# Four graph layers with layer norm: two nodes to a partition, other section and fold orders, a halved last product

## The chip, the cores and the metric

The kernel runs on one core of a Trainium2 chip. The metric is the device time of one execution in microseconds (us). Before the change it is 255.64 us, the median of 3 runs (255.56 to 255.88).

## The reference

The inputs are x (16 graphs, 512 nodes, 64 features), adj (16, 512, 512), and small weights. Each of four layers is `x = layernorm(x + f(x, adj))`, in fp32, with the norm over the 64 features and without scale or shift:

- mean: adj divided by its row sums (at least 1), times x
- linear: (adj x) W1^T
- Chebyshev of order 4: with d = rowsum^(-1/2) and L = I - d adj d, the sum over k = 0 to 3 of T_k(L) x W2_k, plus a bias. The kernel writes it with powers of d adj d, so it needs three products with adj, one behind the other
- conv: adj (x W3), plus a bias

Six products with adj for each graph, each of them 512x512 by 512x64.

## The kernel before

**Pairs and layout.** Two graphs make a pair q, 0 to 7. A product of a pair has the state (128 partitions of nodes, 64 features) as the loaded operand and streams `at`, the transposed adjacency, so that the 64 features of the one graph come out on partitions 0 to 63 and those of the other on 64 to 127, with the 512 nodes along the free axis, in a PSUM bank `pt` (two of them). It takes 16 matmuls of 512 columns (L457), over four chunks c of nodes, for each c both graphs g. ACT copies `pt` to `pt_sb` (two buffers, L574). A *fold* brings the result back to nodes on partitions, in one of six PSUM banks (`ring`): four transposes for the mean, CHEB0 and CHEB1 steps and for the Chebyshev sum (L464), or a multiplication with a block matrix of the weight, wide (8 matmuls, L478) or narrow (L473, only where all folds of the section are LINEAR or CONV). The CHEB0 fold also transposes x/d (L488). Node n lies on partition n // 4, in place n % 4 (`p t`).

**Turning.** adj is needed transposed. Each graph is four jobs (chunk c each). For the first 32 jobs (graphs 0 to 7) TensorE makes four 128x128 transposes (L415, L427) that read `a_rows` with a step of 4 elements (`c:nodes:tiles`), and ACT (L566) or DVE (L668) copies the bank to `at`. From job 32 (`EARLY`) on the graphs are loaded in blocks of 32 x 128, and DVE turns a job by one 32x32-block transpose (L678), also with a step of 4.

**Between fold and next product.** For a layer's end: DVE adds the residual (L722, for the mean L697 to L704, for the Chebyshev sum L716 too), ACT squares (L600), DVE sums (L727), POOL takes the root by a power (L855), DVE scales (L735) and, after the linear layer, also makes z = x d (L740). POOL adds biases (L875) and makes x/d (L862). After CHEB0 and CHEB1 DVE scales the result (L745). `mix` (L516, L520) sums the four Chebyshev terms from stacked copies by ACT (L589), and ACT copies the sum (L596).

**Order.** Every engine's order is written out by hand from the list `SECTIONS`: a section has one or two products, all of them first, then the mixes, then the folds in `fold_order` (CHEB2 last). DVE does the section's residuals, then one turn, the sums of squares, two turns, the scalings, and the remaining turns (`JOBS_IN`). Before the sections stand three mean products with eight turned jobs behind each, and then the fold (`FIRST`). SP issues all loads and stores, one DMA for two graphs of x or out, one for a graph of adj (two for graphs 0 and 1, four for the blocked ones); three buffers `a_rows` hold graphs in turn. The last section is one product, CONV of pair 7, and all that follows it is in line.

Of the kernel before, what the change touches and what calls it, by code (L numbers as in the profile page):

```python
# [10 lines left out]
SLOTS = 4  # L11
# [3 lines left out]
RING = 6  # L15

# [4 lines left out]

FIRST = [(MEAN, 0), (MEAN, 1), (MEAN, 2)]
SECTIONS = [
    [(MEAN, 3), (LINEAR, 0)], [(LINEAR, 1), (LINEAR, 2)],
    [(LINEAR, 3), (CHEB0, 0)], [(CHEB0, 1), (CHEB0, 2)],
    [(CHEB0, 3), (CHEB1, 0)], [(CHEB1, 1), (CHEB1, 2)],
    [(CHEB2, 0), (CHEB1, 3)], [(CHEB2, 1), (CHEB2, 2)],
    [(CHEB2, 3), (CONV, 0)], [(CONV, 1), (MEAN, 4)],
    [(CONV, 2), (MEAN, 5)], [(CONV, 3), (MEAN, 6)],
    [(MEAN, 7), (LINEAR, 4)], [(LINEAR, 5), (LINEAR, 6)],  # L30
    [(LINEAR, 7), (CHEB0, 4)], [(CHEB0, 5), (CHEB0, 6)],
    [(CHEB0, 7), (CHEB1, 4)], [(CHEB1, 5), (CHEB1, 6)],
    [(CHEB2, 4), (CHEB1, 7)], [(CHEB2, 5), (CHEB2, 6)],
    [(CHEB2, 7), (CONV, 4)], [(CONV, 5), (CONV, 6)], [(CONV, 7)],
]
PRODUCTS = FIRST + [step for section in SECTIONS for step in section]


def fold_order(section):

    return [step for step in section if step[0] != CHEB2] + [step for step in section if step[0] == CHEB2]


FOLDED = FIRST + [step for section in SECTIONS for step in fold_order(section)]
# [3 lines left out]
POWER_STEPS = [step for step in PRODUCTS if step[0] in (CHEB0, CHEB1)]  # L48
LINEAR_STEPS = [step for step in PRODUCTS if step[0] == LINEAR]
# [4 lines left out]
for section in SECTIONS:  # L54
    STACKED += [step for step in section if step[0] == CHEB2]
    for step in section:
        STACKED += [step] if step[0] in (CHEB0, CHEB1) else []
        STACKED += [("x", step[1])] if step[0] == CHEB0 else []
# [3 lines left out]
EARLY = 32  # L62
JOBS_IN = [0, 0, 2, 6, 6, 6, 4, 0, 2, 3, 3] + [0] * 12
JOBS = [list(range(EARLY + sum(JOBS_IN[:k]), EARLY + sum(JOBS_IN[:k + 1]))) for k in range(len(SECTIONS))]
# [3 lines left out]
def uses_in(section):  # L68

    uses = [("mix", q) for s, q in section if s == CHEB2]  # L70
    for step in fold_order(section):
        uses += [("x", step[1])] if step[0] == CHEB0 else []
        uses += [("sum", step[1]) if step[0] == CHEB2 else step]
    return uses


USES = [("job", job) for job in range(16)] + [(MEAN, 0)]
USES += [("job", job) for job in range(16, 24)] + [("w1", 0), (MEAN, 1)]
USES += [("job", job) for job in range(24, EARLY)] + [(MEAN, 2)]
for section in SECTIONS:  # L80
    USES += uses_in(section)


def resnorm_kernel(nc, x, adj, w1, w2, b2, w3, b3, out):
# [9 lines left out]
    a_view = adj.rearrange("b (p t) m -> b p t m", p=P)  # L94
# [4 lines left out]
    a_blocks = adj.rearrange("b (i r t) (j m) -> b j r t i m", i=groups, r=group, m=P)  # L99
    x_view = x.rearrange("(q g) (p t) f -> q p g (t f)", g=2, p=P)  # L100
    out_view = out.rearrange("(q g) (p t) f -> q p g (t f)", g=2, p=P)

    ctx = ExitStack()
    with ctx:  # L104
# [22 lines left out]
        pt_sb = [sb(f"pt_sb{k}", [P, nodes]) for k in range(2)]  # L127
# [21 lines left out]
        w1_rows = sb("w1_rows", [feat, wide])  # L149
        w1_sb = sb("w1_sb", [P, feat])  # L150
        w2_sb = sb("w2_sb", [P, 4, feat])
# [3 lines left out]
        w_power = sb("w_power", [P, 4, feat])  # L155
        w_sum = sb("w_sum", [P, 8])

        w_tmp = z[SLOTS - 1]

# [75 lines left out]

        def load_count(b):

            return sum(16 * (1 if n * tiles < EARLY else groups) for n in range(b % A_BUFS, b + 1, A_BUFS))
# [4 lines left out]
        def pt_of(s, q):  # L243
            return PRODUCTS.index((s, q)) % 2

        def by_dve(job):
            return job >= EARLY or job % rows in (2, 5)
# [696 lines left out]
```

## Time and profile before

| | us |
|---|---|
| median of 3 runs | 255.64 |
| profiled execution | 255.54 |
| its span | 253.6 |
| TensorE busy | 241.3 (95%) |
| VectorE (DVE) busy | 156.0 (62%) |
| GpSimd (POOL) busy | 107.4 (42%) |
| ScalarE (ACT) busy | 103.3 (41%) |
| mean granted TensorE clock | 0.992 |

Busy time is the union of an engine's instructions. The chain of waits is followed back from the last instruction, at each step to what released it. Line numbers are those of the kernel before.

### The profile page before, as it was taken

The page shows a single profiled execution, that of the slowest core. Times are in us where ns is not written, and L with a number is a line of the kernel's source. Part 1 is how long each engine was busy: PE and PEld are TensorE (multiplying, and loading weights), DVE is VectorE, ACT ScalarE, POOL GpSimd, SP SyncE. Part 2 cuts the span into 40 slices and gives each one's busy share as a digit, 9 for nine tenths or more (in the row PEclk, how much of TensorE's full clock was granted, in tenths as well). Part 3 has the DMA queues.
Part 4 walks back from the last instruction along what each step waited for, and adds up shares of the span by engine and source line. Part 5 has one row for each costly group of instructions (what it writes and reads, how often), then busy time and mean ns, then how long its engine had stood idle before and what let it go on. Part 6 is the DMA issues. An engine that isn't in the chain of part 4 may idle for free.

```text
span 253.6 us, 3546 instructions
## 1 busy us (share of the span) xinstructions
PE 241.3 (95%) x1329; PEld 111.1 (44%) x1329; DVE 156.0 (62%) x256; ACT 103.3 (41%) x178; POOL 107.4 (42%) x97
## 2 busy tenths in 40 slices
PE   7899999999999999999999999999999999999970
PEld 6765673454444243333444344444434333334430
DVE  0436786767858998956969996667402205066462
ACT  2443574331575461543312222324557435333130
POOL 1420489299730000408256357699500002253752
PEclk9999999999999999999999999999999999999996
DMA  6999799300107999900010111000000000000112
GB/s 231 398 365 352 234 179 215 58 3 1 41 0 163 209 207 215 162 0 0 0 44 1 41 41 44 0 0 3 0 0 1 3 0 0 0 3 0 41 44 83
DMA packets 22960, 21.46 MB, mean 85 GB/s; under 512 B 1056, under 2 KB 21600, under 8 KB 22176
## 3 DMA queue, kind: packets, MB, share of 16 engines
q1 hardware_dynamic: 22688, 20.98, 32.8%
q0 software_dynamic: 256, 0.26, 0.3%
q8 instruction: 11, 0.18, 0.3%
q14 instruction: 5, 0.04, 0.1%
HBM read 19.14 MB, written 2.10 MB: 84 GB/s over the span
## 4 chain that ended last, share of the span: by engine, by line
PE 89%; ACT 4%; issue 2%; DMA 2%; POOL 1%; DVE 1%; POOLq 1%
PE pt L457 65%; PE ring L464 5%; PE ring L415 4%; PE ring L478 4%; PE ring L520 3%; PE ring L516 3%; PE ring L473 2%; PE ring L427 2%; PE ring L488 2%; DMA a_rows<-in_adj_dram 2%; ACT at L566 1%; POOL rstd L855 1%; ACT pt_sb L596 1%; ACT pt_sb L574 1%; POOLq L104 1%
## 5 line engine op out<-in xcount | busy, mean ns | idle before, releaser
L855 POOL TENSOR_TENSOR rstd<-var_eps,minus_half 128x8 f32<-128x8 f32 x32 | 52.2, 1644 | 125.1 <-DVE var_eps L727 125.1
L457 PE MATMUL pt<-at,z 128*64 128x512 f32 x384 | 85.4, 595 | 0.0
L457 PE MATMUL pt<-at,xf 128*64 128x512 f32 x256 | 57.5, 594 | 0.0
L574 ACT ACTIVATE pt_sb<-pt 128x512 f32<-128x512 f32 x40 | 23.9, 596 | 76.6 <-PE pt L457 76.4
L457 PEld LDWEIGHTS pt<-at,z 128*64 128x64 f32 x384 | 26.5, 137 | 50.0 <-issue 50.0
L735 DVE TENSOR_TENSOR xf<-y,rstd 128x512 f32<-128x512 f32 x32 | 25.8, 806 | 26.2 <-POOL rstd L855 26.2
L600 ACT ACTIVATE square<-y 128x512 f32<-128x512 f32 x32 | 20.2, 631 | 39.2 <-DVE y L722 26.9
L678 DVE STREAM_TRANSPOSE at<-a_rows 128x512 f32<-128x512 f32 x32 | 34.0, 1109 | 0.0
L457 PEld LDWEIGHTS pt<-at,xf 128*64 128x64 f32 x256 | 18.0, 137 | 32.1 <-issue 31.8
L457 PE MATMUL pt<-at,centred 128*64 128x512 f32 x128 | 29.1, 595 | 2.0 <-ACT at L566 1.5
L745 DVE TENSOR_TENSOR z<-ring,inv_sum 128x512 f32<-128x512 f32 x16 | 10.8, 688 | 30.6 <-PE ring L464 30.5
L727 DVE TENSOR_REDUCE var_eps<-square 128x8 f32<-128x520 f32 x32 | 21.6, 688 | 2.2 <-ACT square L600 1.4
L464 PE MATMUL ring<-ident,pt_sb 128*128 128x128 f32 x128 | 19.7, 279 | 0.7
L464 PEld LDWEIGHTS ring<-ident,pt_sb 128*128 128x128 f32 x128 | 14.2, 141 | 8.6 <-issue 6.5
L457 PEld LDWEIGHTS pt<-at,centred 128*64 128x64 f32 x128 | 9.6, 137 | 17.6 <-issue 17.6
L566 ACT ACTIVATE at<-ring 128x512 f32<-128x512 f32 x24 | 12.9, 597 | 8.3 <-PE ring L427 6.6
L589 ACT ACTIVATE last_two<-pt 64x512 f32<-64x512 f32 x16 | 9.5, 591 | 10.7 <-PE pt L457 10.5
L847 POOL TENSOR_TENSOR d<-rowsum,minus_half 128x8 f32<-128x8 f32 x8 | 13.1, 1642 | 0.0
L415 PEld LDWEIGHTS ring<-ident,a_rows 128*128 128x128 f32 x96 | 11.8, 209 | 2.4 <-issue 2.4
L415 PE MATMUL ring<-ident,a_rows 128*128 128x128 f32 x96 | 12.3, 287 | 0.0
L875 POOL TENSOR_TENSOR z<-xf,b_sb 128x512 f32<-128x512 f32 x8 | 10.2, 1277 | 4.6 <-DVE xf L735 4.6
L478 PEld LDWEIGHTS ring<-fold,pt_sb 128*128 128x128 f32 x72 | 8.7, 191 | 6.4 <-issue 5.7
(73 smaller groups left out, 215.2 us busy)
## 6 DMA issues: line engine op xcount, KB each, us to landing
a_rows<-in_adj_dram SPq DMA_DIRECT2D x32, 256.0 KB, 6.7
a_rows<-in_adj_dram SPq DMA_DIRECT2D x6, 1024.0 KB, 7.6
a_rows<-in_adj_dram SPq DMA_DIRECT2D x4, 512.0 KB, 5.6
centred<-in_x_dram SPq DMA_DIRECT2D x8, 256.0 KB, 7.1
out_dram<-xf SPq DMA_DIRECT2D x8, 256.0 KB, 2.1
w_sb<-in_L_gnn_weight_dram POOLq DMA_DIRECT2D x2, 64.0 KB, 6.3
b_sb<-in_L_gnn_bias_dram POOLq DMA_DIRECT2D x2, 32.0 KB, 6.5
w_rows<-in_L_gnn_W_dram POOLq DMA_DIRECT2D x2, 16.0 KB, 5.4
```

The source lines that it names most:

```text
L415: last = nc.tensor.transpose(bank_of(use)[:, t * P:(t + 1) * P], a_rows[b % A_BUFS][:, t, c:nodes:tiles], ident[:, :])
L457: last = nc.tensor.matmul(pt[n % 2][g * feat:(g + 1) * feat, :], source[:, g * tiles + c, :], at[q % AT_SLOTS][:, g, c, :], start=(c == 0) ...
L464: last = nc.tensor.transpose(to[:, t * P:(t + 1) * P], pt_sb[pt_of(s, q)][:, t * P:(t + 1) * P], ident[:, :])
L478: last = nc.tensor.matmul(to[:, t * P:(t + 1) * P], rows_t[:, t * P:(t + 1) * P], matrix[:, :], start=(t == 0), stop=(t == tiles - 1), ski ...
L566: nc.scalar.activation(at[q % AT_SLOTS][:, g, c, :], bank_of(use)[:, :], ACT.Copy)\
L574: nc.scalar.activation(pt_sb[n % 2][:, :], pt[n % 2][:, :], ACT.Copy).then_inc(pt_copied, 1)
L600: nc.scalar.activation(square[q % 2][:, :, 0:feat], y[q % 2][:, :, :], ACT.Square, scale=feat ** -0.5).then_inc(squared, 1)
L678: nc.vector.transpose(at[q % AT_SLOTS][:, g, c, :].rearrange("p (k r) -> p k r", r=group), blocks[:, :, c:P:tiles]).then_inc(at_by_dve, 1)
L727: nc.vector.tensor_reduce(cols_of(var_eps, q), square[q % 2][:, :, :], AX.X, ALU.add)\
L735: nc.vector.tensor_tensor(xf[k][:, :, :], y[q % 2][:, :, :], by_row(rstd, q), ALU.mult)\
L847: nc.gpsimd.tensor_tensor(cols_of(d, q), cols_of(rowsum, q), minus_half[:, :], ALU.pow)\
L855: nc.gpsimd.tensor_tensor(cols_of(rstd, q), cols_of(var_eps, q), minus_half[:, :], ALU.pow)\
```

## The change

- **Layout.** Node n lies now on partition (n mod 256) // 2, in place 2 (n // 256) + n mod 2: two neighbouring nodes share a partition. Transposes read with a step of 2 elements (`block_of`). DMAs of x and out move 512 B runs (1 KB before), those of unblocked graphs 4 KB runs (8 KB before), and x and out take one DMA for a graph or two for a blocked graph. Blocked graphs hold blocks in another order; in the DVE transpose the pattern has one index more.
- **Eighth graph.** `EARLY` is 28: DVE turns graph 7 (jobs 28 to 31), before add_mean(2). 512 B block loads start with graph 7.
- **Start.** 4 filler transposes instead of 10 before graph 1; the copies left to DVE are jobs 5 and 7, then 0 and 2 of each eight; the fold of a mean product stands behind three turned jobs instead of eight; a mean product waits for each chunk of its second graph instead of for all; the w1 transpose comes earlier and the preparation of the weights later. place_weights stands behind the first ACT copy of the sections. Some weight buffers lie in z, and `pt_sb` has three buffers (`ROWS_T`).
- **Sections.** Products and folds have lists of their own. The sections with the last CHEB0 and the CHEB1 products hold three products; 20 sections instead of 23. LINEAR 0 comes before MEAN 3, CHEB0 0 before LINEAR 3. The fold of CHEB0 4 goes to the following section.
- **Last product.** CONV 7 is made in halves of 256 columns; copy, fold, residual, square, sum, root, scaling and store follow in halves. Its stores are four, two issued by SP, two by ACT.

```diff
+ROWS_T = 3
 SECTIONS = [
-    [(MEAN, 3), (LINEAR, 0)], [(LINEAR, 1), (LINEAR, 2)],
-    [(LINEAR, 3), (CHEB0, 0)], [(CHEB0, 1), (CHEB0, 2)],
-    [(CHEB0, 3), (CHEB1, 0)], [(CHEB1, 1), (CHEB1, 2)],
-    [(CHEB2, 0), (CHEB1, 3)], [(CHEB2, 1), (CHEB2, 2)],
...
+    ([(LINEAR, 0), (MEAN, 3)], [[(LINEAR, 0), (MEAN, 3)]]),
+    ([(LINEAR, 1), (LINEAR, 2)], [[(LINEAR, 1), (LINEAR, 2)]]),
+    ([(CHEB0, 0), (LINEAR, 3)], [[(CHEB0, 0), (LINEAR, 3)]]),
+    ([(CHEB0, 1), (CHEB0, 2)], [[(CHEB0, 1), (CHEB0, 2)]]),
+    ([(CHEB0, 3), (CHEB1, 0), (CHEB1, 1)], [[(CHEB0, 3), (CHEB1, 0), (CHEB1, 1)]]),
+    ([(CHEB1, 2), (CHEB2, 0), (CHEB1, 3)], [[(CHEB1, 2), (CHEB1, 3), (CHEB2, 0)]]),
+    ([(CHEB2, 1), (CHEB2, 2)], [[(CHEB2, 1), (CHEB2, 2)]]),
+    ([(CHEB2, 3), (CONV, 0)], [[(CONV, 0), (CHEB2, 3)]]),
...
+    ([(LINEAR, 7), (CHEB0, 4)], [[(LINEAR, 7)]]),
+    ([(CHEB0, 5), (CHEB0, 6)], [[(CHEB0, 4), (CHEB0, 5), (CHEB0, 6)]]),
+    ([(CHEB0, 7), (CHEB1, 4), (CHEB1, 5)], [[(CHEB0, 7), (CHEB1, 4), (CHEB1, 5)]]),
+    ([(CHEB1, 6), (CHEB2, 4), (CHEB1, 7)], [[(CHEB1, 6), (CHEB1, 7), (CHEB2, 4)]]),
...
-EARLY = 32
-JOBS_IN = [0, 0, 2, 6, 6, 6, 4, 0, 2, 3, 3] + [0] * 12
+EARLY = 28
+FIRST_LATER = 32
+JOBS_IN = [0, 1, 3, 5, 8, 7, 0, 2, 3, 3] + [0] * 10
...
-    a_view = adj.rearrange("b (p t) m -> b p t m", p=P)
+    a_view = adj.rearrange("b (u p v) m -> b p u (v m)", u=2, v=2)
+    x_view = x.rearrange("(q g) (u p v) f -> q g p u (v f)", g=2, u=2, v=2)
...
-            return job >= EARLY or job % rows in (2, 5)
+            return job >= EARLY or job % rows in ((5, 7) if job < rows else (0, 2))
...
+        def block_of(c):
+            first = c // 2 * 2 * P + c % 2
+            return slice(first, first + 2 * P - 1, 2)
...
-                                               a_rows[b % A_BUFS][:, t, c:nodes:tiles], ident[:, :])
+                                               a_rows[b % A_BUFS][:, t, block_of(c)], ident[:, :])
...
                 for c in range(tiles):
+                    if s == MEAN:
+                        job = q * rows + tiles + c
+                        if q < SLOTS:
+                            pe.wait_ge(at_by_act, act_jobs(job))
+                        pe.wait_ge(at_by_dve, dve_jobs(job))
...
-            keep_busy(10)
+            keep_busy(4)
             turn_half(1, 0)
             turn_half(1, 1)
+            for q in range(3):
+                product(MEAN, q)
+                for job in range(8 * q + 8, 8 * q + 11):
+                    turn(job)
...
+                fold(MEAN, q)
+                for job in range(8 * q + 11, min(8 * q + 16, EARLY)):
+                    turn(job)
...
+            def last_product(s, q, h):
+                n = PRODUCTS.index((s, q))
+                pe.wait_ge(pt_copied, copy_count(*PRODUCTS[n - 2 + h]))
+                pe.wait_ge(norm_done, norm_count(CHEB2, q))
+                half = slice(h * nodes // 2, (h + 1) * nodes // 2)
+                for c in range(tiles):
+                    for g in range(2):
+                        last = nc.tensor.matmul(pt[(n + h) % 2][g * feat:(g + 1) * feat, 0:nodes // 2],
+                                                xf[q % SLOTS][:, g * tiles + c, :], at[q % AT_SLOTS][:, g, c, half],
+                                                start=(c == 0), stop=(c == tiles - 1))
+                last.then_inc(product_done, 1)
...
+            for h in range(2):
+                last_product(*LAST, h)
+            for h in range(2):
+                last_fold(*LAST, h)
...
-                nc.vector.transpose(at[q % AT_SLOTS][:, g, c, :].rearrange("p (k r) -> p k r", r=group),
-                                    blocks[:, :, c:P:tiles]).then_inc(at_by_dve, 1)
+                blocks = blocks.rearrange("p (k u m) -> p u k m", u=2, m=P)
+                first = c // 2 * 2 * group + c % 2
+                nc.vector.transpose(at[q % AT_SLOTS][:, g, c, :].rearrange("p (u k r) -> p u k r", u=2, r=group),
+                                    blocks[:, :, :, first:first + 2 * group - 1:2]).then_inc(at_by_dve, 1)
...
+            sum_squares(MEAN, 1)
+            set_up_weights()
+            take_turned(24)
             take_turned(26)
+            for job in range(EARLY, FIRST_LATER):
+                turn(job)
             add_mean(2)
...
+                    if n == len(SECTIONS) - 1:
+                        normalise(*norms[0])
+                        for h in range(2):
+                            last_residual(*LAST, h)
+                        last_variance(*LAST, 0)
+                        normalise(*norms[1])
+                        continue
...
+            last_variance(*LAST, 1)
+            for h in range(2):
+                last_normalise(*LAST, h)
...
+            def last_root(s, q, h):
+                pool.wait_ge(variance_done, norm_count(s, q) + h)
+                nc.gpsimd.tensor_tensor(half_cols(rstd, q, h), half_cols(var_eps, q, h),
+                                        minus_half[:, 0:tiles].rearrange("p (g t) -> p g t", g=2), ALU.pow)\
+                    .then_inc(rstd_done, 1)
```

## Rows read from the trace of the kernel before

**Rows 1.** The page: busy time by engine, and the chain's shares.

```profile
PE 241.3 (95%) x1329; PEld 111.1 (44%) x1329; DVE 156.0 (62%) x256; ACT 103.3 (41%) x178; POOL 107.4 (42%) x97
...
PE 89%; ACT 4%; issue 2%; DMA 2%; POOL 1%; DVE 1%; POOLq 1%
```

**Rows 2.** The chain in order of time: start us, us, what.

```profile
12.09 3.65 PE pt L457 x16
15.75 4.04 PE ring L415 x32
19.79 0.44 PE ring L464 x4
...
37.83 7.10 PE pt L457 x32
...
44.96 0.61 ACT pt_sb L574
...
46.77 7.02 PE pt L457 x32
...
73.32 7.02 PE pt L457 x32
...
98.94 0.61 ACT pt_sb L596
...
100.25 7.02 PE pt L457 x32
...
163.83 1.79 PE ring L473 x32
165.62 6.87 PE pt L457 x32
172.49 1.09 PE ring L478 x8
```

**Rows 3.** Timeline of 9 to 10 us: start, us, engine, line, operation.

```profile
9.01 2.09 PE L427 MATMUL ring<-ident,a_rows 128*128 128x128 f32 x16
9.86 0.75 POOL L833 DMA_DIRECT2D w_rows<-in_L_gnn_W_dram  x1 [8.40 <-DMA a_rows<-in_adj_dram]
```

**Rows 4.** Windows; the last three: granted clock, DMA share, GB/s.

```profile
6.00:12.00 6.00, 5.10 (x38) 4.91 (x36) 2.65 (x5) 3.15 (x6) 2.14 (x4) 1.00 1.02 395
...
30.00:36.00 6.00, 6.00 (x41) 4.10 (x37) 5.50 (x18) 2.69 (x5) 5.51 (x10) 1.00 1.02 208
```

**Rows 5.** Groups by line and shape: busy us, mean ns.

```profile
L678 DVE STREAM_TRANSPOSE at<-a_rows 128x512 f32<-128x512 f32 x32 | 34.0, 1109 | 0.0
...
L668 DVE COPY at<-ring 128x512 f32<-128x512 f32 x8 | 5.5, 690 | 8.3 <-PE ring L415 6.6 <-PE ring L427 1.7
...
L850 POOL TENSOR_TENSOR inv_d<-rowsum,d 128x8 f32<-128x8 f32 x8 | 1.7, 208 | 0.6
```

**Rows 6.** Timeline of VectorE, 37 to 54 us.

```profile
37.35 0.17 DVE L687 TENSOR_SCALAR inv_deg<-ring 128x8 f32<-128x8 f32 x1
...
45.54 0.17 DVE L687 TENSOR_SCALAR inv_deg<-ring 128x8 f32<-128x8 f32 x1 [1.73 <-PE ring L464]
...
53.64 0.69 DVE L740 TENSOR_TENSOR z<-xf,d 128x512 f32<-128x512 f32 x1
```

**Rows 7.** Timeline of the issues at 79 us and of the end.

```profile
78.80 1.14 SPq L364 DMA_DIRECT2D centred<-in_x_dram  x2
...
244.66 0.60 ACT L574 ACTIVATE pt_sb<-pt 128x512 f32<-128x512 f32 x1 [2.07 <-PE pt L457]
...
245.88 0.69 DVE L735 TENSOR_TENSOR xf<-y,rstd 128x512 f32<-128x512 f32 x1 [0.91 <-POOL rstd L855]
...
247.87 0.69 DVE L727 TENSOR_REDUCE var_eps<-square 128x8 f32<-128x520 f32 x1 [0.70 <-ACT square L600]
248.65 1.64 POOL L855 TENSOR_TENSOR rstd<-var_eps,minus_half 128x8 f32<-128x8 f32 x1 [2.80 <-DVE var_eps L727]
...
251.04 0.37 SPq L368 DMA_DIRECT2D out_dram<-xf  x1
```

More of the change, by code:

```diff
@@ L74, in uses_in @@
     return uses
[L77 to L81, printed above, removed]
+USES = [("job", job) for job in range(8)]
+for q, use in enumerate(((MEAN, 0), (MEAN, 1), (MEAN, 2))):
+    USES += [("job", job) for job in range(8 * q + 8, 8 * q + 11)]
+    USES += [("w1", 0)] if q == 1 else []
+    USES += [use] + [("job", job) for job in range(8 * q + 11, min(8 * q + 16, EARLY))]
+for section_products, section_groups in SECTIONS:
+    USES += uses_in(section_products, folds_of(section_groups))
+USES += [("half", 0), ("half", 1)]
 def resnorm_kernel(nc, x, adj, w1, w2, b2, w3, b3, out):
@@ L528, in _ @@
             turn_half(0, 1)
-            keep_busy(10)
+            keep_busy(4)
             turn_half(1, 0)
             turn_half(1, 1)
-            product(MEAN, 0)
-            for job in range(8, 16):
-                turn(job)
-            fold(MEAN, 0)
-            product(MEAN, 1)
-            for job in range(16, 24):
-                turn(job)
-            use = ("w1", 0)
-            wait_taken(pe, use)
-            pe.wait_ge(weights_loaded, 16 * 8)
-            nc.tensor.transpose(bank_of(use)[:, 0:feat], w1_rows[:, :], ident[0:feat, 0:feat]).then_inc(bank_filled, 1)
@@ L543, in _ @@
-            fold(MEAN, 1)
-            product(MEAN, 2)
-            for job in range(24, 32):
-                turn(job)
-            fold(MEAN, 2)
-            for section in SECTIONS:
-                for step in section:
+            for q in range(3):
+                product(MEAN, q)
+                for job in range(8 * q + 8, 8 * q + 11):
+                    turn(job)
+                if q == 1:
+                    use = ("w1", 0)
+                    wait_taken(pe, use)
+                    pe.wait_ge(weights_loaded, 16 * 8)
+                    nc.tensor.transpose(bank_of(use)[:, 0:feat], w1_rows[:, :], ident[0:feat, 0:feat])\
+                        .then_inc(bank_filled, 1)
+                fold(MEAN, q)
+                for job in range(8 * q + 11, min(8 * q + 16, EARLY)):
+                    turn(job)
@@ new lines, in last_fold @@
+            def last_fold(s, q, h):
+                n = PRODUCTS.index((s, q))
+                use = ("half", h)
+                pe.wait_ge(pt_copied, copy_count(s, q) + h)
+                wait_taken(pe, use)
+                for t in range(tiles // 2):
+                    for half in range(2):
+                        own = slice(half * feat, (half + 1) * feat)
+                        last = nc.tensor.matmul(bank_of(use)[own, t * P:(t + 1) * P],
+                                                pt_sb[(n + h) % ROWS_T][:, t * P + half * feat:t * P + (half + 1) * feat],
+                                                fold_3[:, :], start=(t == 0), stop=(t == 1), skip_group_check=True)
+                last.then_inc(bank_filled, 1)
@@ L551, in _ @@
+            for products, fold_groups in SECTIONS:
+                folds = folds_of(fold_groups)
+                for step in products:
                     product(*step)
-                for s, q in section:
+                for s, q in products:
                     if s == CHEB2:
                         mix(q)
-                narrow = all(step[0] in (LINEAR, CONV) for step in section)
-                for step in fold_order(section):
+                narrow = all(step[0] in (LINEAR, CONV) for step in folds)
+                for step in folds:
@@ L823, in _ @@
                     centre(CENTRE_IN[n])
+            last_variance(*LAST, 1)
+            for h in range(2):
+                last_normalise(*LAST, h)
         @block.gpsimd
```

320 lines of the change are left out of this document (193 added, 127 removed).

## The prediction

> **What bounds the kernel now.** I read the page's busy shares first, then the chain of waits, then that chain in order of time. TensorE is busy for 95% of the span and carries 89% of the chain [rows 1]: the reader is to see that no other engine has more than 4%. In order of time it is the two start-ups that differ from a pure TensorE stream: the first product starts at 12.09 us, and from the last matmul to the end lie another 9 us [rows 2, 7]. Between them a section of two products repeats: 7.02 us of products, then short folds. So a microsecond counts only if it is (a) before the first product, (b) a TensorE instruction, (c) a gap between products, or (d) behind the last product. DVE, ACT and POOL matter where they come late for TensorE. The profiled execution took 255.54 us for a span of 253.6 us, 0.10 below the median of 255.64; I work in the former and add 0.1.
>
> **First products.** TensorE's second graph is turned from 9.01 us in 2.09 us [rows 3]; then the product waits for all copies, until 12.09. POOL, which waits for the second half of graph 1, went on at 9.86, so that half landed near 9.8. Six fewer filler transposes let the first half's turn come earlier, but its second half still waits for the load. x is now loaded in pieces of 512 B where they were 1 KB: the large-piece loads ran at 395 GB/s and the 512 B ones at 208 GB/s [rows 4], so x0 (0.26 MB, 0.66 us at the one, 1.26 us at the other) puts this half back by at most 0.6; I take 0.3. Turning starts at 10.1, takes 0.9 to 1.0, and the product, which now waits chunk by chunk, follows at once: 11.1 instead of 12.09, **1.0 us** (0.6 to 1.3).
>
> **From there to the end of the pair with the fourth mean product.** Before: 12.09 to 44.93, 32.84 us [rows 2]. After: three single products of 3.59 us and a pair of 7.1, 17.9; 20 jobs of turning instead of 24 (the four of graph 7 go to DVE); three folds of 0.44 us, the w1 transpose (0.1) and 0.15 of pipeline fill for each of the three, 1.9. A job is four transposes. Today 32 of them take 4.04 us, 0.126 us each, while the four that turn a product take 0.44 us, 0.110 each [rows 2]. The first read the operand with a step of 4 elements, the second in a run; the new layout reads with a step of 2. That step is in no row. Bounds: 0.110 and 0.126 (a step of 2 slower than a step of 4 has nothing for it). I take 0.112, since the rows say that it is the step that costs. 20 jobs then are 9.0 us (10.1 at the upper bound). Sum 28.8 us, so **4.0 us** (2.9 to 4.1).
> The Trainium skill, SBUF — State Buffer, the section on the DMA port swizzle, says that SBUF has lines of 16 bytes, wants at least two hits on a line for full bandwidth, and charges each access that crosses to a new one. A step of 4 fp32 elements is one hit a line, a step of 2 is two. The trace agrees with the charge at a step of 4 (0.126 against 0.110 us); no row here has a step of 2. By that rule alone the job would cost 0.44 us and the term would be 4.1 us.
> For DVE the same step: its 32x32 transposes took 1109 ns on average where its copy of an equal 128x512 tile took 690 ns [rows 5]. Bounds for a turn afterwards: 0.69 and 1.11; I take 0.8. It has a third index in the pattern, which no row prices; that is a rival below.
>
> **Folds of the first section.** Before, the fold of the second product waits for ACT's copy, 0.61 us [rows 2]: 1.84 us from the end of the pair to 46.77. After, the first fold is the wide one (1.09) and hides the copy of the second product; 1.09 + 0.15 + 0.44 = 1.68. **0.15 us**. ACT has place_weights and a square between the two copies; they lie beside the mean product as long as POOL's fold set-up is done by about 37 us.
>
> **What is late next: DVE.** It now turns graph 7 before add_mean(2). In the profile DVE starts add_mean(2) at 37.35 and ends z of pair 0 at 54.33, 17.0 us [rows 6]. Of these 1.7 was a wait for TensorE's fold (1.73 ahead of 45.54, the first instruction of add_mean(3)), which goes, as DVE is now late; and pair 0's rstd (1.6 us on POOL [rows 7]) now comes ahead of pair 3's. With about 1 us for the square that now stands behind place_weights: 17.0 - 1.7 - 1.6 + 0.9 = 14.6. By the new order DVE reaches the four turns at about 32.3 us (the copy of job 26, turned at 31.6), ends them at 35.5 (36.7 at 1.11 each), and has z ready at 50.1 (51.3). TensorE wants it, since the first Chebyshev product has moved ahead of the last linear one, at 39.9 + 1.7 + 8.8 = 50.4. So nothing is lost at 0.8 us a turn and 0.9 us at 1.11. Graph 7's load must also be there by 32.3: it starts when graph 4 is turned, near 25, and needs 5.0 us at 208 GB/s [rows 4], so some 31; one microsecond of margin. Loads 3 and 5 have margins of 1 us as well. I set aside **0.4 us** (0 to 2.5) for these three.
>
> **Three among powers.** Three sections of before, 73.32 to 100.25 us, 26.93 us [rows 2], become two. They contain two waits for an ACT copy of 0.61 us (the row at 98.94 is the second), each in part hidden behind one fold. The same work without them: six products of 3.51 (21.06), seven turnings of 0.44 (six of products, one of x; 3.08), one mix (1.72), two fills of 0.15: 26.16. The third copy buffer lets three products stand between folds; product n waits for the copy of product n-2, which has 3.5 us for 0.61. 0.77 for each half of the pairs, **1.5 us** together. Here DVE has 5, 8 and 7 turns beside sections of 8.9, 12.4 and 13.7 us; with 8 x 1.11 + 3.4 it is just full at the upper bound and free at 0.8, and what it computes is needed a section later. Cover holds.
> The fold of the last linear product stands alone and becomes narrow: two narrow folds take 1.79 us and shorten the next pair from 7.02 to 6.87, 0.82 each, against 1.09 for a wide one [rows 2]. **0.25 us**. The moved fold of CHEB0 4 costs what it did.
>
> **Last product in halves.** Before: product ends at 244.6, ACT's copy at 244.66, DVE's last sum ends at 248.56, POOL's root takes 1.64 us, after the scaling the store is issued at 251.04, and the span ends at 253.6 [rows 7]. After, in before's time: halves end at 242.9 and 244.6; the first copy is hidden; folds of 0.45 end at 245.1 and 245.5; DVE's half operations take about 0.37. Sums: first half 246.4; then pair 6's scaling (0.69, waiting since 245.9) to 247.15; second sum 247.5. POOL's root of 4 columns instead of 8 has no row: below 1.64, and above its half less the fixed part; a plain 128x8 product took 0.208 us [rows 5], so with cost by columns it is 0.92. I take 0.95. Roots end at 247.4 and 248.5, scalings at 247.9 and 248.9. With 1.64 it would be 250.2. But the stores: pair 6 now goes in four DMAs, then two on SP's queue. SP needed 1.14 us for two block-like issues and 0.37 for a single store [rows 7]; at 0.5 each from 247.2 the last one begins at 249.7. The last store is 64 KB instead of 256 KB, which cuts some 0.4 of the 2.55 us to the end. End 251.9: **1.6 us** (0.8 with a root of 1.64 and a last store as long as the whole one, 2.2 with issues of 0.37). The two stores of ACT are issued by an engine that is idle by then.
>
> **Sum.** 1.0 + 4.0 + 0.15 - 0.4 + 1.5 + 0.25 + 1.6 = 8.1. 255.54 - 8.1 = 247.4, as a median 247.5 us.
>
> **Rivals.**
> A. Step of 2 costs what a step of 4 costs, on both engines. For: no row separates step from other causes, such as the source of the operand. Against: DVE's copy and transpose differ by 420 ns with equal elements. Then 1.1 us less from turning and 0.9 for z of pair 0: 249.5.
> B. Late loads. 512 B pieces for x, 4 KB instead of 8 KB for the graphs, graph 7 in 512 B pieces, and products that come earlier: DVE stands at graph 7's load with everything behind it. For: the DMA engines are fully busy, 1.02 of their share, in both stretches [rows 4], and margins are 1 us. Against: TensorE never waited for one after the second graph. If graph 7 lands at 34.5 instead of 31, 2 us more is lost: 249.7.
> C. The tail gives half: POOL's root keeps 1.64 and the last store its 2.55 us: 248.3. For: neither half size has a row. Against: POOL's product of 128x8 takes 0.208, so the rest of the root is work by the element.
> D. Nothing is late and turning costs 0.110; SP issues at 0.4: 246.6.
> E, the other side: DVE's transposes with the extra index and short runs become much slower. Place: the four turns of graph 7 ahead of z of pair 0, and the 8 turns of the section with three powers, behind which the power for the second CHEB2 product of the next section waits some 17 us. Price: 4 (t - 0.9) at the first, 8 t + 3.4 - 17 at the second. At t = 2.5 that is 6.4 and 6.4, 12.8 us: 260.3. It decides from t about 2.1. For: no row has this pattern. Against: the element count and the 32-element blocks are the same.
> F. The new order of folds brings waits of its own in the middle (stack, ring or y buffers): at 0.5 us in ten of the 20 sections the time is 252.4. For: DVE, ACT and POOL each keep one order, and it is new. Against: each bank is asked for again only six uses later, and ACT is busy for less than half of the span.
>
> **Chances.** Forecast (246.7 to 248.5) 0.52, D 0.12, A 0.12, B 0.09, C 0.08, F 0.02, E 0.05. The range takes in D's lower bound and A, B and C with their own spread: 245.8 to 250.3. A measurement of this kernel tells 0.2% (0.5 us) from no change: all but E are faster, 0.95; of E's 0.05 its edge near t = 2.1 is no change, 0.01, and the rest slower, 0.04.
>
> **What would show it.** First product at 11.1; 32 transposes of turning at 3.5 to 3.6 us instead of 4.04; DVE's transpose near 0.8 us; pair 3's mean product ending near 39.9; the first Chebyshev product at about 50.4, with no idle TensorE ahead of it; no ACT copy in the chain between the power products; POOL's half root near 0.95; the last store issued near 243.2 (249.7 less the 6.5 gained ahead of it). Wrong would be: a TensorE wait of over 1 us anywhere between 12 us and the last product, or DVE's transpose above 1.1 us.

## The result, and the profile of the changed kernel

The changed kernel takes 252.91 us, the median of 20 runs (252.21 to 255.67); the kernel before took 255.63 in the same rounds. The ratio is 0.9907 [0.9887, 0.9928]: 2.7 us gained where 8.1 were forecast, and the time lies above the range. The profiled execution took 252.46 us for a span of 250.5, 3.1 less than the one of before. Medians, ranges and ratios here and below are of fast runs; one run of one kernel (254.82 us) was slow and isn't counted.

The page of the changed kernel: busy time, the chain's shares, and DVE's transposes. The first two answer to [rows 1], the third to [rows 5].

```profile
PE 236.8 (95%) x1331; PEld 110.0 (44%) x1331; DVE 146.0 (58%) x263; ACT 101.2 (40%) x176; POOL 107.3 (43%) x98
...
PE 89%; DMA 5%; ACT 1%; POOL 1%; DVE 0%; POOLq 0%; issue 0%
...
L801 DVE STREAM_TRANSPOSE at<-a_rows 128x512 f32<-128x512 f32 x36 | 23.0, 687 | 4.6 <-DMA a_rows<-in_adj_dram 4.6
```

TensorE's share is what it was, and ACT's 4% of the chain, the waits for its copies, is down to 1%. The DMA's share is up from 2% to 5%, since the chain now passes through the load of graph 4, for which TensorE waits 0.4 us at 22.3. A DVE turn costs 0.69 us, as much as its copy of an equal tile. The chain of the changed kernel in order of time (start us, us, what), against [rows 2]:

```profile
10.64 12.05 DMA a_rows<-in_adj_dram
22.74 1.71 PE ring L484 x12
25.23 2.51 PE ring L484 x20
...
33.88 7.02 PE pt L529 x32
40.90 1.09 PE ring L550 x8
42.42 7.02 PE pt L529 x32
...
51.23 6.92 PE pt L529 x32
...
68.98 10.45 PE pt L529 x48
...
81.33 10.45 PE pt L529 x48
...
94.96 7.02 PE pt L529 x32
...
167.20 0.87 PE ring L545 x16
168.07 6.87 PE pt L529 x32
...
234.56 3.48 PE pt L626 x32
240.03 1.38 POOL rstd L1066
```

The first product starts at 10.63. From row to row the lead over before grows: 1.46 us at the first product, 4.0 at the end of the pair with the fourth mean product (44.93 before, 40.90 now), 4.3 where the section with the first Chebyshev product starts (55.57 before, 51.23 now), 5.3 behind the sections with three powers, 6.56 at the end of the last product (244.6 before, 238.04 now). The forecast had 6.5 there. All that is missing is behind it: before, 10.9 us of the execution follow the last product (255.54 - 244.6), now 14.4 (252.46 - 238.04), where 9.3 were forecast.

TensorE's timeline of the changed kernel from 8 to 15 us (start, us, operation):

```profile
8.15 2.46 PE L496 MATMUL ring<-ident,a_rows 128*128 128x128 f32 x16
10.63 3.65 PE L529 MATMUL pt<-at,centred 128*64 128x512 f32 x16
```

The timeline of the end, all engines, against [rows 7]:

```profile
240.03 2.36 POOL L1066 TENSOR_TENSOR rstd<-var_eps,minus_half 128x4 f32<-128x4 f32 x2 [0.81 <-DVE var_eps L937]
...
241.45 0.43 DVE L942 TENSOR_TENSOR xf<-y,rstd 128x256 f32<-128x256 f32 x1 [0.56 <-POOL rstd L1066]
241.91 1.73 ACTq L767 DMA_DIRECT2D out_dram<-xf  x2
242.43 0.43 DVE L942 TENSOR_TENSOR xf<-y,rstd 128x256 f32<-128x256 f32 x1 [0.55 <-POOL rstd L1066]
243.45 1.48 SPq L465 DMA_DIRECT2D out_dram<-xf  x2
```

Every computation is over at 242.86. The windows of the changed kernel behind that (last three: clock, DMA share, GB/s) show what runs until the end:

```profile
240.00:242.00 2.00, 0.00 (x0) 0.00 (x0) 1.31 (x3) 0.07 (x1) 1.97 (x2) 1.00 0.28 77
242.00:244.00 2.00, 0.00 (x0) 0.00 (x0) 0.43 (x1) 0.00 (x0) 0.39 (x1) 0.67 0.28 82
244.00:246.00 2.00, 0.00 (x0) 0.00 (x0) 0.00 (x0) 0.00 (x0) 0.00 (x0) 0.50 0.28 77
246.00:248.00 2.00, 0.00 (x0) 0.00 (x0) 0.00 (x0) 0.00 (x0) 0.00 (x0) 0.50 0.29 85
248.00:250.00 2.00, 0.00 (x0) 0.00 (x0) 0.00 (x0) 0.00 (x0) 0.00 (x0) 0.50 0.21 63
```

and the same view of the kernel before, where its last store (256 KB) lands:

```profile
252.00:252.50 0.50, 0.00 (x0) 0.00 (x0) 0.00 (x0) 0.00 (x0) 0.00 (x0) 0.50 1.02 348
252.50:253.00 0.50, 0.00 (x0) 0.00 (x0) 0.00 (x0) 0.00 (x0) 0.00 (x0) 0.50 0.42 141
```

The share is a mean over 16 DMA engines. Before, all of them work for a moment, at 348 GB/s. Now the share stands at 0.28 for eight microseconds, which is what four or five busy engines of 16 would give, at about 80 GB/s, and the flow never pauses. From 240 to 250 us some 770 KB go out, that is the stores of pairs 5, 6 and 7, each 262 KB. The stores of the last product share this narrow flow with those of earlier pairs.

The single packets of the trace say how many engines. Every store ends with packets of 4 bytes: 16 for each store of before, but 4 for each of the changed kernel's last twelve (48 in all). I read them as one for each engine that took part. From 240 to 249 us 3 to 6 packets are in flight at a time, 4 or 5 for most of it, against 16 to 18 in the middle of before's last store. The first packet of the three pairs starts at 239.55 and the last one ends at 249.71, so their 786 KB take 10.2 us.

### The profile page after: what moved, and what is told of

Its sections match the earlier page's. It is cut to its first block, busy times and chain, and to the rows that moved or that the text cites. A ratio compares the mean times of both kernels' runs of the same rounds, so it can differ in the third digit from the quotient of the medians.

```text
span 250.5 us, 3606 instructions
## 1 busy us (share of the span) xinstructions
PE 236.8 (95%) x1331; PEld 110.0 (44%) x1331; DVE 146.0 (58%) x263; ACT 101.2 (40%) x176; POOL 107.3 (43%) x98
## 4 chain that ended last, share of the span: by engine, by line
PE 89%; DMA 5%; ACT 1%; POOL 1%; DVE 0%; POOLq 0%; issue 0%
PE pt L529 63%; PE ring L536 5%; DMA a_rows<-in_adj_dram 5%; PE ring L550 3%; PE ring L592 3%; PE ring L588 3%; PE ring L484 3%; PE ring L545 2%; PE ring L496 2%; PE ring L560 2%; PE pt L474 1%; PE pt L626 1%; POOL rstd L1066 1%; ACT pt_sb L696 0%; POOLq L121 0%
## 5 line engine op out<-in xcount | busy, mean ns | idle before, releaser
L1012 POOL TENSOR_TENSOR rstd<-var_eps,minus_half 128x8 f32<-128x8 f32 x31 | 50.5, 1641 | 116.7 <-DVE var_eps L850 116.7
L529 PE MATMUL pt<-at,xf 128*64 128x512 f32 x240 | 53.9, 595 | 0.0
L674 ACT ACTIVATE pt_sb<-pt 128x512 f32<-128x512 f32 x39 | 23.2, 596 | 62.2 <-PE pt L529 61.7
L529 PEld LDWEIGHTS pt<-at,xf 128*64 128x64 f32 x240 | 16.8, 137 | 30.5 <-issue 30.3
L801 DVE STREAM_TRANSPOSE at<-a_rows 128x512 f32<-128x512 f32 x36 | 23.0, 687 | 4.6 <-DMA a_rows<-in_adj_dram 4.6
L536 PE MATMUL ring<-ident,pt_sb 128*128 128x128 f32 x128 | 18.3, 276 | 0.2
L536 PEld LDWEIGHTS ring<-ident,pt_sb 128*128 128x128 f32 x128 | 14.4, 141 | 4.8 <-issue 4.1
L666 ACT ACTIVATE at<-ring 128x512 f32<-128x512 f32 x20 | 10.8, 601 | 10.5 <-PE ring L496 5.6
L1032 POOL TENSOR_TENSOR z<-xf,b_sb 128x512 f32<-128x512 f32 x8 | 10.2, 1276 | 4.5 <-DVE xf L858 4.5
L1032 POOL TENSOR_TENSOR xf<-xf,b_sb 128x512 f32<-128x512 f32 x8 | 11.0, 1374 | 1.1
L484 PEld LDWEIGHTS ring<-ident,a_rows 128*128 128x128 f32 x80 | 10.1, 208 | 3.0 <-issue 1.6
L484 PE MATMUL ring<-ident,a_rows 128*128 128x128 f32 x80 | 11.0, 288 | 0.4 <-DMA a_rows<-in_adj_dram 0.4
```

What stands on the lines that cost most here:

```text
L484: last = nc.tensor.transpose(bank_of(use)[:, t * P:(t + 1) * P], a_rows[b % A_BUFS][:, t, block_of(c)], ident[:, :])
L529: last = nc.tensor.matmul(pt[n % 2][g * feat:(g + 1) * feat, :], source[:, g * tiles + c, :], at[q % AT_SLOTS][:, g, c, :], start=(c == 0) ...
L536: last = nc.tensor.transpose(to[:, t * P:(t + 1) * P], rows_t_of(s, q)[:, t * P:(t + 1) * P], ident[:, :])
L666: nc.scalar.activation(at[q % AT_SLOTS][:, g, c, :], bank_of(use)[:, :], ACT.Copy)\
L674: nc.scalar.activation(rows_t_of(s, q)[:, :], pt_of(s, q)[:, :], ACT.Copy).then_inc(pt_copied, 1)
L801: nc.vector.transpose(at[q % AT_SLOTS][:, g, c, :].rearrange("p (u k r) -> p u k r", u=2, r=group), blocks[:, :, :, first:first + 2 * grou ...
```

## The experiments

Two theories were set against each other. Theory 1: the four-dimensional form in which x and out are moved for the pairs with blocked graphs, `(i u r v)` with i = 4 outermost, runs on four DMA engines, and the stores back up. Theory 2: the price is in issuing more and smaller DMAs. Lines of kernels that follow differ by the edits.

**The last pair's stores cut by 32 partitions.** Eight DMAs without the outer dimension of 4.

```diff
-                sp.dma_start(out_blocks[LAST[1], 0, h], tiles_of(xf[LAST[1] % SLOTS], 0, h))\
...
+                for i in range(2):
+                    sp.dma_start(out_groups[LAST[1], i, :, :, h], rows_of(xf[LAST[1] % SLOTS], i)[:, :, h])\
...
+                for i in range(2, groups):
+                    act.dma_start(out_groups[LAST[1], i, :, :, h], rows_of(xf[LAST[1] % SLOTS], i)[:, :, h])\
```

> Changed kernel; only pair 7's four stores are replaced by eight of 32 KB, each over 32 neighbouring partitions (outer dimension 32 instead of 4). Theory 1 (a store whose outermost dimension is 4 runs on 4 of the 16 DMA engines: share 0.28 and 83 to 88 GB/s from 240 to 249.5 us in the changed kernel): pair 5's and 6's stores still fill four engines until about 245.5, pair 7's go to all engines, the span ends near 246.5 to 247.5 instead of 250.5, median near 249. Theory 2 (512 B runs, or the number of DMAs and their issue, is what is slow): eight DMAs of the same 512 B runs end no earlier, 252.5 to 254 us.

Measured 250.95 us (250.67 to 252.77, 6 runs), ratio 0.9831 [0.9808, 0.9855], span 249.1. Windows of this kernel:

```profile
242.00:244.00 2.00, 0.00 (x0) 0.00 (x0) 0.65 (x2) 0.00 (x0) 0.74 (x1) 0.70 0.31 87
244.00:246.00 2.00, 0.00 (x0) 0.00 (x0) 0.00 (x0) 0.00 (x0) 0.00 (x0) 0.50 0.67 105
```

More issues and yet 2.0 us faster: theory 2 can't be the main one. The share leaves 0.28 as soon as the new stores run, at 244, and each of the eight ends with 16 packets of 4 bytes. Less came back than the 249 that theory 1 had expected. The older stores flow on at four engines until about 246, and SP's four issues take 2.62 us, until 246.35; which of the two holds the end was not separated. The 105 GB/s are those of a mixture, and don't show that small pieces are slow: their packets take 76 to 93 ns while the older stores run beside them, and 27 ns, like all others of 512 B, from 246.5 on.

**The same outer dimension in the kernel before.** Stores of before written with `(i r)`, 4 x 32, for one graph each.

```diff
-    out_view = out.rearrange("(q g) (p t) f -> q p g (t f)", g=2, p=P)
+    out_view = out.rearrange("(q g) (i r t) f -> q g i r (t f)", g=2, i=4, r=32)
```

> Kernel before; its store of a pair (partitions as one dimension of 128, runs of 1 KB) becomes two, one for a graph, with the partitions as 4 x 32 on the memory side. Theory 1: if the outer 4 survives, each store uses 4 engines at about 85 GB/s, the last 256 KB take 3.1 us instead of 0.7, plus the rest of pair 6's: 2.5 to 4 us slower, 258 to 260 us. If the two dimensions are merged again into 128 the time stays at 255.6 (one issue more, up to 0.4 us). Theory 2: 1 KB runs are kept, so no more than 0.5 us slower.

Measured 255.84 us (10 runs), ratio 1.0015 [1.0007, 1.0024]. Its window from 252 to 253 us:

```profile
252.00:253.00 1.00, 0.00 (x0) 0.00 (x0) 0.00 (x0) 0.00 (x0) 0.00 (x0) 0.50 0.74 246
```

The kernel before has 0.72 and 245 GB/s in the same window, and each store here ends with 16 packets of 4 bytes too, so it ran on all 16 engines. The strides of i and r continue each other, so my reading is that the two were merged into 128; no view shows the pattern itself. This said nothing on theory 1 as meant. It shows that writing 128 partitions as 4 x 32 costs nothing where the strides continue each other, and that two DMAs for one cost 0.3 to 0.4 us here.

**The store form itself in the kernel before.** Pairs 4 to 7 with the changed kernel's stores, where u stands between i and r; the rows of the output come in another order.

```diff
+    out_blocks = out.rearrange("(q g) (i u r v) f -> q g u i r (v f)", g=2, u=2, r=group, v=2)
...
-                sp.dma_start(out_view[q], runs_of(xf[q % SLOTS])).then_inc(stored[q % SLOTS], 16)
...
+                        sp.dma_start(out_blocks[q, g, u], own[:, first:first + 2, :].rearrange("p v f -> p (v f)"))\
+                            .then_inc(stored[q % SLOTS], 16)
```

> Kernel before, whose stores of pairs 4 to 7 take the changed kernel's form, four DMAs of 64 KB with an outer dimension of 4 and 512 B runs (so output rows of these pairs lie in another order than the reference's). Theory 1: share of the DMA engines 0.28 while storing; pairs 5, 6 and 7 are normalised at 245.0, 246.6 and 251.0, their 786 KB at 84 GB/s end at about 255.5, the span at 256, time 257.5 to 258.5, 2 to 3 us slower than before. Theory 2 (something in the changed kernel's order, not the form of the stores): within 0.7 us of 255.6.

Measured 258.73 us (258.38 to 259.19, 4 runs), ratio 1.0124 [1.0111, 1.0137]: 3.2 us lost against 255.57 in the same rounds, with only these stores changed. A window of this kernel against the one of before above:

```profile
252.00:254.00 2.00, 0.00 (x0) 0.00 (x0) 0.00 (x0) 0.00 (x0) 0.00 (x0) 0.50 0.29 87
```

Here 0.29 and 87 GB/s, as behind the last product of the changed kernel, and 4 packets of 4 bytes for each store. Theory 1 holds: the store form alone costs 3.2 of the 3.5 us by which the changed kernel's end is longer than before's (14.4 against 10.9). It brings 512 B runs and four DMAs for one as well as the dimension of 4. That the issues aren't it was shown by the eight stores above. That the runs aren't it is shown by the next kernel, whose last two stores have runs of 512 B too, over 128 partitions: a packet takes 27 ns in both kernels, and the 131 KB of its last store pass in 0.58 us, from 245.26 to 245.84.

**The plain layout (n // 4) from pair 4 on, all other parts kept.** No blocked form in loads of x and in stores, DVE's transposes with a step of 4 again, last stores in halves over 128 partitions.

```diff
+    out_plain = out.rearrange("(q g) (p t) f -> q p g (t f)", g=2, p=P)
+    out_half = out.rearrange("(q g) (p h t) f -> q h p g (t f)", g=2, p=P, h=2)
...
+                if q >= SLOTS:
+                    sp.dma_start(out_plain[q], runs_of(own)).then_inc(stored[q % SLOTS], 16)
+                    return
...
+            sp.dma_start(out_half[LAST[1], 0], half_runs(xf[LAST[1] % SLOTS], 0)).then_inc(stored[LAST[1] % SLOTS], 16)
```

> Changed kernel, but pairs 4 to 7 (graphs 8 to 15) keep the layout of before (node n on partition n // 4): block loads and DVE's transposes with a step of 4 as before, x and out of a pair in one DMA with 128 partitions as outer dimension and 1 KB runs; the last pair's store is one DMA of 128 KB for each half (512 B runs), one on SP, one on ACT. Theory 1 (four engines): everything ahead of the last product stays within 0.5 us, the last store goes out at about 242.9 and the span ends at 245.3 to 245.8, so 247.3 to 247.9 us, the time that I forecast. Theory 2 (the length of the runs or the halving makes the end slow): not below 250 us. Third: DVE's 32 transposes of 1.11 instead of 0.69 us fill the sections with 8 and 7 turns and TensorE starts to wait: the last product starts over 1 us later.

Measured 248.95 us (248.54 to 249.46, 4 runs), ratio 0.9741 [0.9728, 0.9754]: 4.0 us better than the changed kernel. What separates the two behind the last product is the form and number of the stores: the spans go on for 12.5 us there (250.5 - 238.04) and 7.2 here. The end of its timeline on SP's and ACT's queues (span 246.7):

```profile
243.33 0.37 SPq L485 DMA_DIRECT2D out_dram<-xf  x1
...
244.31 0.43 ACTq L785 DMA_DIRECT2D out_dram<-xf  x1
```

The span ends 2.4 us behind the start of the last issue, and the tail of 7.2 us is the forecast's: it had 7.3 (251.9 less 244.6). And its products were 1.4 us later than the changed kernel's (last one from 235.98), which the lines for DVE's transposes and for a product of pair 7 explain:

```profile
L817 DVE STREAM_TRANSPOSE at<-a_rows 128x512 f32<-128x512 f32 x32 | 33.6, 1104 | 0.0
...
145.58 2.08 PE L548 MATMUL pt<-at,centred 128*64 128x512 f32 x8 [1.09 <-DVE at L817]
```

With the new step a DVE turn costs 0.69, with the old one 1.10, and then the turns come late for the mean product of pair 7.

**One turn moved ahead of the second scaling,** in that kernel.

```diff
                     for step in norms:
                         normalise(*step)
+                        if len(norms) == 2 and step is norms[0]:
+                            for job in jobs[1:2]:
+                                turn(job)
```

> As h1_plain_later (16-engine stores, later pairs in the layout of before, halved last product), and DVE makes the second turn of a section between the two scalings, where it stood 0.91 us for POOL's second root. In h1_plain_later TensorE waited 1.09 us for DVE's last turn in the middle of pair 7's mean product (145.58) and 0.23 us for ACT ahead of a fold (141.03). If DVE, with transposes of 1.10 us instead of 0.69, is what costs there, three sections give back 0.9 us each on DVE, the wait goes and the last product starts at 234.6 instead of 235.98: 247.5 to 247.8 us. If the wait is the load of graph 15 or anything but DVE's queue, the time stays at 248.9.

Measured 247.69 us (247.16 to 249.48, 6 runs), ratio 0.9693 [0.9668, 0.9718]. TensorE's product of pair 7 in it has no wait:

```profile
143.83 3.65 PE L548 MATMUL pt<-at,centred 128*64 128x512 f32 x16
```

So the stall was a matter of order, and at 247.7 the sum of the forecast is there, with another layout than the one it was made for and in part for other reasons.

**What halves are worth.** The last product whole, once in the plain layout from pair 4 on, once in the changed kernel; the same edit.

```diff
+    ([(CONV, 7)], [[(CONV, 7)]]),
...
-            for h in range(2):
-                last_product(*LAST, h)
```

> As h1_plain_later, but the last CONV product whole, with one store of 256 KB, as in the kernel before. From the rows of before the chain behind the last product is 9.0 us (244.6 to 253.6), so the span ends at 238.0 + 9.0 = 247.0 and the time is 249.0 us; halving is then worth 1.3 to 1.6 us when the stores run on 16 engines. If halving is worth nothing by itself, 247.5 to 248.

> Changed kernel with the last CONV product whole (its stores four, all on SP, still outer dimension 4). Theory 1: 786 KB of pairs 5 to 7 go through four engines at 83 to 85 GB/s from about 239.7 in either form and end near 249, so the time stays within 0.7 us of the changed kernel (252.3 to 253.4): halving buys nothing there. Theory 2 (issue on two queues and small pieces are what is slow): this form is at least 1 us faster, below 251.9.

Measured 250.98 us (250.79 to 252.41, 5 runs, ratio 0.9834 [0.9814, 0.9853]) and 253.04 us (252.84 to 254.05, 4 runs, 0.9908 [0.9892, 0.9924]). With 16 engines for the stores halves gain 2.0 us (250.98 - 248.95), of which 1.8 are the shorter tail of the profiled executions (9.0 against 7.2 us of span; 1.6 were forecast). With four they gain nothing that can be told (253.04 against 252.91), since the queue of stores sets the end in either case: the 786 KB take 10.1 us in the one and 10.2 in the other. My expectation for the first was 2 us too low: its last product ends at 239.97 where 238.0 was taken, with the same wait of 1.1 us at pair 7 as its sister and one of 0.8 for a load.

**Graph 7 turned by TensorE,** as before.

```diff
-EARLY = 28
+EARLY = 32
```

> Changed kernel with EARLY = 32: TensorE turns the eighth graph again and graph 7 is loaded in one DMA of 4 KB runs. If these four jobs were plain TensorE time on the path, the last product starts 4 x 0.51 = 2.0 us later and the time is 254.9. If the eighth graph on DVE costs something in turn (late z of pair 0, or DVE waiting for its load), less than 2.0 us is lost; below 1 us if DVE had set the pace there.

Measured 254.81 us (253.89 to 255.75, 12 runs), ratio 0.9974 [0.9961, 0.9986]: 1.9 us slower; in the profiles the last product starts 1.6 us later. The move to DVE is worth 1.6 to 1.9 us, nearly all of the four jobs at 0.5 us each.

**Transposes that read in a run.** TensorE's transposes read 128 neighbouring columns instead of every second one; the products so get wrong columns.

```diff
-            first = c // 2 * 2 * P + c % 2
-            return slice(first, first + 2 * P - 1, 2)
+            return slice(c * P, (c + 1) * P)
```

> Changed kernel, whose TensorE transposes of adj read 128 neighbouring elements instead of every second one, so the output is not the reference's. My prediction took 0.112 us for a transpose with a step of 2; the changed kernel shows 0.1255 (20 in 2.51 us). If the step (any step above 1) is the cost, 20 transposes take 2.2 us here (0.110 each) and the last product starts some 1.2 us earlier. If it is something else in these transposes, they stay at 0.1255.

One profiled execution, 252.25 us. TensorE's chain rows at about 25 us in this kernel:

```profile
25.61 2.18 PE ring L483 x20
```

20 transposes in 2.18 us, 0.109 each, where the changed kernel needs 2.51 (0.126) with its step of 2 and the one before 4.04 for 32 (0.126) with its step of 4 [rows 2]. For TensorE's transposes a step of 2 costs what a step of 4 costs: later kernels have rows of 20 at 2.40 to 2.52 us at either step. The weight loads show it too, 208 ns on average at a step of 2 and 209 at 4 on the pages, and 140 (the median) in this kernel. Its total doesn't show the 1.3 us, because its first product started at 12.04 us, 1.4 later: it waited 1.6 us for graph 1.

**Ten fillers** instead of four in the changed kernel, to see if that wait hangs on the start.

```diff
-            keep_busy(4)
+            keep_busy(10)
```

> Changed kernel with 10 filler transposes ahead of graph 1 instead of 4. They end at 8.8 us instead of 8.15. My prediction said that the second half of graph 1 lands near 9.8, so that the fillers hide behind it and nothing changes (0 to 0.2 us). The changed kernel turned this half at 9.38 without a wait, so the other reading says 0.65 us slower, 253.3 to 253.6, in executions where the half is there, and nothing where it lands late (first product at 12.0 and 12.4 us in two of my runs).

Measured 253.22 us (252.26 to 255.37, 6 runs), ratio 0.9912 [0.9883, 0.994]: no difference that can be told, neither from nothing nor from the 0.65 us of the one reading. In its profiled execution, 255.37 us, the first product started at 13.31. That execution was 2.9 us longer than the changed kernel's profiled one, its first product came 2.7 us later, and TensorE had stood 2.2 us for graph 1 behind the fillers. So here the fillers were hidden behind the load, and it is this load that makes such an execution long.

**The plain layout for all pairs,** against the version with one turn moved, once more.

```diff
-    a_view = adj.rearrange("b (u p v) m -> b p u (v m)", u=2, v=2)
+    a_view = adj.rearrange("b (p u v) m -> b p u (v m)", u=2, v=2)
...
-            first = c // 2 * 2 * P + c % 2
-            return slice(first, first + 2 * P - 1, 2)
+            return slice(c, nodes, tiles)
```

> As i1_turn_between, but all pairs in the layout of before (node n on partition n // 4, step of 4 for TensorE's transposes and DVE's, x in one DMA of 1 KB runs for a pair). If two neighbouring nodes on a partition buy nothing but the faster DVE transpose of graph 7, DVE's four turns ahead of z of pair 0 take 4 x 1.1 instead of 4 x 0.62 us, 1.9 us more, against the slack of 0.3 us seen at the first Chebyshev product (z at 50.9, wanted at 51.2): 1 to 1.6 us slower than i1_turn_between, 249. If x0's 512 B pieces are why graph 1 lands at 9.6 to 10.2 us in four of nine profiles of the new layout (never in three of the old), that gives back some and the executions lie closer together: 247.7 to 248.5.

> The kernel of i1_turn_between again, on the same chip as k1_all_plain, so that the two can be compared: 247.7 us, executions from 247.2 to 249.5.

Measured 247.99 us (247.94 to 248.33, 5 runs, ratio 0.9707 [0.9694, 0.9719]) and 248.18 us (247.05 to 249.08, 6 runs, 0.9705 [0.9682, 0.9728]). The medians are equal, and the one without the new layout has a fifth of the spread. Its first turn of graph 1, and that of the other one, from TensorE's timelines:

```profile
9.87 1.23 PE L515 MATMUL ring<-ident,a_rows 128*128 128x128 f32 x8 [0.21 <-DMA a_rows<-in_adj_dram]
11.11 3.65 PE L548 MATMUL pt<-at,centred 128*64 128x512 f32 x16
```

```profile
9.98 2.52 PE L515 MATMUL ring<-ident,a_rows 128*128 128x128 f32 x16 [2.29 <-DMA a_rows<-in_adj_dram]
12.51 3.65 PE L548 MATMUL pt<-at,centred 128*64 128x512 f32 x16
```

In the plain layout the first product came at 11.11, just the forecast's 11.1; in the new one it came between 10.3 and 10.7 in five profiles and between 12.0 and 13.3 in five others.

But equal medians are two effects here. From the first product to the start of the last one the all-plain kernel takes 224.31 us (11.11 to 235.42), the two executions of the other one 223.34 and 224.02. Its DVE needs 4.19 us for the four turns of graph 7, where the changed kernel's needs 2.48, and TensorE waits 0.5 us for z of pair 0. So in these executions the new layout saves 0.3 to 1.0 us in the middle and gives it back where graph 1 lands late. The shortest execution is 247.05 with it and 247.94 without.

## Why the prediction was wrong

**The step that failed** is the last one, "Last product in halves", and in it the sentence on the stores: "at 0.5 each from 247.2 the last one begins at 249.7. The last store is 64 KB instead of 256 KB, which cuts some 0.4 of the 2.55 us to the end." It priced the issue of each store and took its transfer to be like that of before, only smaller. The transfer was the term: with 4 outermost these DMAs use 4 of 16 engines at about 80 GB/s, and the 786 KB of the last three pairs need 10.2 us, from 239.55 to 249.71. The tail was 5.1 us longer than forecast (14.4 against 9.3). The pattern alone costs 3.2 us in the kernel before, and without it the changed kernel's tail is 7.2 us of span where 7.3 were forecast. No rival named it; C came nearest in place, for other reasons, and B had looked at loads only.
The Trainium skill states it, in DMA: Bandwidth & Descriptors, "Why a DMA increments its semaphore by 16 and not by 1": the engines that a DMA gets are the largest number up to 16 that divides the slowest dimension of both sides. For 4 x 32 x 128 elements that is 4. The trace agrees: a share of 0.28 and 4 packets of 4 bytes for a store, and 0.74 and 16 where the strides of the 4 and the 32 continue each other.

**First products.** Forecast 11.1, range 1.0 (0.6 to 1.3) of gain; 10.63 in the profiled execution, 1.46. "That half landed near 9.8" was too late in this execution and too early in others: it was read from a POOL wait that ended with that load [rows 3], in the load order of before. In the five profiles with a first product at 12.0 to 13.3 this gain is absent.

**From there to the pair with the fourth mean product.** 4.0 forecast, 2.6 measured (30.27 us from 10.63 to 40.90 against 32.84). The mis-sized term is the transposes: 0.112 was taken, 0.126 holds, over 80 of them 1.1 us; another 0.4 was the wait for graph 4 ahead of 22.74. The bound of 0.126 stood in the range; the choice between the bounds was wrong. (With 0.110 the prediction's own terms add to 28.6, a gain of 4.2 and not 4.1.) With the first product's 1.46 the two terms are 0.5 above and 1.4 below.
The Trainium skill, SBUF — State Buffer, the section "Specifications (TRN2)", asks for two hits on each 16-byte line, which a step of 2 gives. For DVE the runs agree: 0.687 us at a step of 2, 1.10 at 4, and 0.690 for a copy. For TensorE's transposes they do not: 0.126 at both (0.120 to 0.126 over all kernels), 0.109 in a run.

**Folds of the first section.** 0.15 forecast, 0.32 measured (40.90 to 42.42 is 1.52 against 1.84).

**What is late next: DVE.** DVE wasn't late. Its four turns:

```profile
33.61 2.48 DVE L801 STREAM_TRANSPOSE at<-a_rows 128x512 f32<-128x512 f32 x4
```

They were done at 36.1 and z of pair 0 at 50.92; the product started at 51.23 without a wait. Of the three risks for which 0.4 was set aside none came true; the load that was late by 0.4 us was that of graph 4, which wasn't among them. A turn was 0.62 to 0.69 where 0.8 was taken. E is refuted: the extra index costs nothing. A was right for TensorE alone. The same margins do decide where a turn costs 1.10: there 1.1 us were lost at pair 7, from its order.

**Three among powers.** Sections of 26.93 us take 25.98 now, 0.95 for each half of the pairs, 1.9 for both, 0.77 and 1.5 forecast. The 0.18 more for each half is in the products: six in two rows of three take 20.90 (2 x 10.45) where 21.06 was counted. The turnings with their fills (0.59 + 1.31 + 1.46) and the mix (1.72) came as counted.

**The narrow fold.** 0.25 forecast, 0.37 measured: 0.22 in the fold (0.87 against 1.09) and 0.15 in the pair behind it (6.87 against 7.02).

**The root in halves.** 0.95 taken, 1.18 measured, so the fixed part is larger: 128x8 takes 1.64, and 128x4 0.46 less. That is 0.46 more than forecast for the two, and it was hidden behind the stores.

To the end of the last product the errors cancel (6.5 forecast, 6.56 measured): gains of 0.5, 0.2, 0.4, 0.4 and 0.1 more against 1.4 less. That sum is right by luck; of its terms only those of the sections and folds are near, each by 0.1 to 0.4 too small. B's price has a slip that changes nothing: its 2 us more give 249.5, not 249.7.

**Open.** Why graph 1 lands late in half of the ten profiled executions of the new layout, so that the first product comes up to 3 us later, wasn't isolated. In the layout of before, with 8 KB runs for the graph and 1 KB runs for x, it never did (four profiles). The trace doesn't say which four engines were used.

## What to carry to other kernels

Price a DMA by its pattern too, not only by bytes and issues: an outermost dimension of 4 that can't be merged gave a quarter of the engines, and it shows where nothing hides it, at the end. Look at the stretch behind the last computation in windows, with the queue that earlier stores have left; a tail that is cut by finer steps gains nothing while a queue sets the end. And where a layout changes for the sake of one engine's access, measure that access first: half of the reason (TensorE) didn't hold, and most of the other half could be had by moving one instruction. And where two versions have equal medians, look whether two effects cancel, and at the spread.

## What the runs showed of the hardware that was not expected

- Stores in a 4 x 32 pattern with another dimension between: share 0.28 to 0.29 at 77 to 87 GB/s, 4 or 5 packets in flight, 4 packets of 4 bytes for each store. A 4 x 32 pattern whose strides continue each other: share 0.74 at 246 GB/s (a plain 128: 0.72 at 245), 16 packets of 4 bytes. Pieces over 32 partitions: 16 as well.
- A packet of 512 B of a store takes 27 ns, on four engines as on sixteen, and one of 1 KB 46 to 48.
- fp32 transposes by TensorE: 0.109 us in a run, 0.120 to 0.126 at a step of 2 or 4. DVE's 32x32 transposes of 128x512: 0.69 at 2, 1.10 at 4.
- Power on POOL: 1.64 us for 128x8, 1.18 for 128x4.
- Behind the last matmul the granted clock stands at 0.50, the lower of its two levels (1.2 GHz), from 244 us on, with no TensorE work since 239.2.
